# 256 constant columns multiplied into an unused bank in each chunk of the last attention block

### What does this kernel compute?

```python
def step(S, inp):
    qt, kt, vt, at, gkt = inp
    S = S * jnp.exp(gkt)[..., None]
    sab = jnp.einsum('bhk,bhkv->bhv', at, S)
    S = S + kt[..., None] * (sab[..., None, :] + vt[..., None, :])
    ot = jnp.einsum('bhk,bhkv->bhv', qt, S)
    return (S, ot)
...
x = x + 0.5 * _L0_ffn_ref(_layernorm(x, axis=-1), ...)
x = x + _L0_attn_ref(_layernorm(x, axis=-1), ...)
x = x + 0.5 * _L0_ffn_ref(_layernorm(x, axis=-1), ...)
```

### Which lines change?

In each of the 16 chunks of the last block TensorE, after its other work of the chunk up to there, multiplies the first columns of a constant with another constant into bank `p2[0]`. There are 256 columns, or 64 in the four chunks (1 to 4) in which outputs are projected. Nothing reads the product. In chunk 0 TensorE first waits until `X` of the last block has been copied out of that bank.

```diff
+            def keep_clock(columns):
+
+                mm(p2[0][:, 0:columns], hs, g.c("collect")[:, 0:columns])
+
...
                     if fills_at(i, c) is not None:
                         project_out(fills_at(i, c))
+                    if i == NBK - 1:
+                        if c == 0:
+                            pe.wait_ge(X_copied, NBK)
+                        keep_clock(BT * 4 if fills_at(i, c) is None else BT)
```

### Where does the old version spend its time?

The page is one execution under the profiler, slowest core; times in us unless marked ns, Lnnn a source line. Parts: engine busy times, 40 slices in busy tenths (PEclk is TensorE's granted clock), DMA queues, the critical chain, the costliest instruction groups (busy, mean ns, idle before and its releaser), DMA issues. The chain is left out here.

```text
span 820.8 us, 9056 instructions
## 1 busy us (share of the span) xinstructions
PE 573.5 (70%) x2703; PEld 398.5 (49%) x2703; DVE 478.7 (58%) x1261; ACT 282.8 (34%) x516; POOL 578.3 (70%) x574
## 2 busy tenths in 40 slices
PE   2536999995476678777677877776780049999960
PEld 2523777774243345444445444553580027777750
DVE  5664333332843588888888788998768012432334
ACT  1113233231366565454545362431141013323310
POOL 1767777766369969898897989845116777777572
PEclk9999999998566889999999999996765569999985
DMA  9913455641305040404041322220120134546517
GB/s 310 407 61 107 133 155 161 192 139 43 101 0 116 1 105 10 116 1 116 7 109 28 89 58 59 64 51 1 35 69 29 51 111 129 160 128 191 169 43 208
DMA packets 79120, 83.35 MB, mean 102 GB/s; under 512 B 7540, under 2 KB 67619, under 8 KB 76000
## 3 DMA queue, kind: packets, MB, share of 16 engines
q1 hardware_dynamic: 70880, 66.49, 29.1%
q0 software_dynamic: 8192, 16.29, 5.9%
HBM read 53.90 MB, written 29.36 MB: 101 GB/s over the span
## 5 line engine op out<-in xcount | busy, mean ns | idle before, releaser
L1044 PE MATMUL att_ps_u<-att_Y_S,constants 128*128 128x256 f32 x256 | 96.4, 460 | 70.2 <-DVE att_Y_S L1588 69.7
L1044 PEld LDWEIGHTS att_ps_u<-att_Y_S,constants 128*128 128x128 f32 x256 | 41.7, 203 | 134.8 <-DVE att_Y_S L1588 132.9
L307 POOL DMA_INDIRECT dispatched_rows<-second_normalised,second_slot x64 | 66.7, 1042 | 40.8 <-DVE second_slot L667 21.6
L307 POOL DMA_INDIRECT dispatched_rows<-first_normalised,first_slot x64 | 67.1, 1048 | 40.1 <-DVE first_slot L667 22.1
L316 POOL DMA_INDIRECT expert_outputs<-second_y,second_put_rows x64 | 69.0, 1077 | 25.1 <-issue 18.5
L316 POOL DMA_INDIRECT expert_outputs<-first_y,first_put_rows x64 | 69.0, 1078 | 23.8 <-issue 18.3
L1604 DVE TENSOR_TENSOR att_Y_S<-att_ps_u,att_K_bar 128x256 f32<-128x256 f32 x128 | 54.1, 423 | 50.5 <-PE att_ps_u L1044 50.1
L1044 PE MATMUL att_ps_o<-att_Z_S,constants 128*128 128x256 f32 x256 | 76.8, 401 | 0.0
L553 ACT ACTIVATE second_hT<-second_bank 128x512 f32<-128x512 f32 x64 | 37.9, 597 | 110.5 <-PE second_bank L446 110.5
L1606 DVE TENSOR_REDUCE att_ps_states<-att_Y_S 128x64 f32<-128x320 f32 x128 | 63.4, 495 | 4.4
L1588 DVE TENSOR_TENSOR att_Y_S<-att_Y_and_decay,att_ps_states 128x320 f32<-128x320 f32 x128 | 62.3, 487 | 5.4 <-DVE att_ps_states L1606 0.5
(11 more groups left out here) (309 smaller groups left out, 1213.9 us busy)
## 6 DMA issues: line engine op xcount, KB each, us to landing
att_X_spread<-spread_columns SPq DMA_DIRECT2D x16, 1024.0 KB, 7.0
first_w<-in_L_ffn_w SPq DMA_DIRECT2D x32, 256.0 KB, 3.4
second_w<-in_L_ffn_w SPq DMA_DIRECT2D x32, 256.0 KB, 3.3
dispatched_rows<-first_expert_rows SPq DMA_DIRECT2D x4, 1024.0 KB, 8.9
expert_outputs<-first_expert_rows SPq DMA_DIRECT2D x4, 1024.0 KB, 15.7
first_expert_rows<-dispatched_rows SPq DMA_DIRECT2D x16, 256.0 KB, 4.0
second_expert_rows<-dispatched_rows SPq DMA_DIRECT2D x16, 256.0 KB, 4.1
second_normalised<-expert_outputs SPq DMA_DIRECT2D x8, 512.0 KB, 6.8
```

Source lines behind the costliest of these rows:

```text
L307: nc.gpsimd.indirect_dma_start(out=g.xe_dram, out_offset=bass.IndirectOffsetOnAxis(ap=R.slot[:, k, t:t + 1], axis=0), in_=xn[:, t, :], in_ ...
L1044: return nc.tensor.matmul(out, w, x, start=start, stop=stop, skip_group_check=not (start and stop))
```

### What were the times without the change?

| | before |
|---|---|
| time, median of 3 runs | 825.99 us (823.14 to 826.69) |
| time of the profiled execution | 822.61 us |
| its span | 820.8 us |
| PE busy | 573.5 us (70%) |
| DVE busy | 478.7 us (58%) |
| POOL busy | 578.3 us (70%) |
| mean granted TensorE clock | 0.883 of full speed |

### What was predicted before the run?

Bound: the state-to-state chain through VectorE and TensorE. Five full savings (2.6 us) and about 0.5 us, perhaps a chunk or two lost, were put at about 2.8 us less: 823.2 us, 8 times in 10 between 818.5 and 827.0.

### Faster or slower?

The edit hardly moved the run time (-0.4%).

The changed kernel takes 820.66 us (median of 14 runs, 819.52 to 823.09) beside 824.22 us for the kernel before (14 runs, 820.58 to 826.69). The ratio is 0.996, with a 95% interval of 0.9947 to 0.9972: about 3.6 us less, clear of noise and small.

The account below looks back on a forecast made before the run.

Parts of the forecast that it names:

- A chunk at half clock costs 0.53 us: Last block: the chain's product takes 1.22 us at half clock, 0.70 at full; a chunk 2.79 us in place of 2.26.
- The extra product fits in idle time at full clock: Last block: 1.88 us of TensorE work in a 2.26 us chunk, costing the chain nothing; 64 columns should also fit.
- The clock is held, or comes back within a few chunks: Last block, where the clock fell after chunk 6: the added product keeps TensorE busy enough for full clock; 0.53 us per chunk.
- Five full savings, 0.5 us for chunks 9 and 10 and the end, less a chunk or two: 2.8 us: Chunks 7 to 15: five full savings, 2.6 us, about 0.5 for 9, 10 and following collections; about 2.8 us less.
- Routing in another clock phase, a microsecond either way: Second layer's routing: it may meet the clock in another phase, a microsecond or two either way.
- Slower by nine times 0.55 us if the clock stayed at half: Chunks 7 to 15: 3.34 us of TensorE in place of 2.79, giving 831 us; slower by over 0.5%, chance 0.07.

### Why was the prediction right?

The prediction, 823.2 us from 825.99 (measured: 820.66 us beside 824.22, ratio 0.996, 0.9947 to 0.9972), rested on the clock, and that was the cause. The point lies 2.5 us above the measured time: 1.8 us of that is the time of the kernel before, which was 825.99 us from three runs and is 824.22 us from 14, and 0.8 us is the gain, 2.8 us in the prediction and 3.6 us measured. In the last block, 16 chunks of four time steps each, the clock of TensorE falls to half in chunk 6 or 7 and, before the change, stayed there for some 24 us. With an extra product of 256 columns in each chunk it is back after 3 to 7 us and stays full, so that a chunk takes 2.26 us in place of 2.79. Width decides: with 16 columns in each chunk, the same instructions otherwise, the clock stayed at half and the time was 824.05 us beside 823.14. With the 256 columns it was 820.42 us beside 823.99.

- **A chunk at half clock costs 0.53 us.** Right. The `u` product on the chain takes 1.22 us in place of 0.70, and chunks 11, 13 and 14 went from 2.79 to 2.26 or 2.27 us.
- **The extra product fits in idle time at full clock.** Right. Chunk 5 takes 2.26 us with and without it, and 0.70 us of idle time are left in it. So do the 64 columns in chunks 1 to 4 fit, whose lengths moved by 0.01 us at most.
- **The clock is held, or comes back within a few chunks.** Right in its second form: it still fell, near 560 us, and was back at about 566.5 us in one trace of the change and 564.0 us in another. In the first trace chunks 8 and 9 were lost by that.
- **Five full savings, 0.5 us for chunks 9 and 10 and the end, less a chunk or two: 2.8 us.** The adding was loose: 2.6 and 0.5 us less one or two chunks of 0.53 us is 2.0 to 2.6 us and not 2.8. The trace gives 2.03 us in the chunks (0.37 in chunk 10, 0.53, 0.52 and 0.52 in chunks 11, 13 and 14, 0.09 in chunk 12) and 0.52 us from chunk 15 to the next stage: 2.55 us. That chunk 12 has little to gain was read rightly: VectorE's sum of outputs fills the wait. Of chunks 9 and 10, which the prediction took together, only chunk 9 has its wait nearly filled: with full clock it took 2.74 or 2.75 us in the four other traces where it ran at full clock, and chunk 10 took 2.41 or 2.42.
- **Nothing said of the first chunks.** Here the sum was short, since the prediction took the one trace of the kernel before, with full clock in chunks 0 to 6, for every execution. In three of the five other kernels profiled without the wide product in chunks 0 to 2, counting the kernel before and the one with 16 columns among the five, the clock fell there too and cost 1.0 us; in none of the three profiled with it. So small a count can be chance. That the kernel before loses this in some of its own executions is likely but was not seen: only one of them was profiled. That one had much full clock: its mean granted clock was 0.883, where 50 later runs of the kernel before have 0.868 to 0.886 with a median of 0.874, and only 6 of them reach 0.883. The 8 runs with 0.882 or more have a median of 821.7 us, the other 42 one of 824.0 us. So most executions of the kernel before have less full clock than its trace, and this fits a gain of 3.6 us in the medians beside 2.55 us in the trace; these figures do not say in which stretch the clock is lost.
- **Routing in another clock phase, a microsecond either way.** It moved little: in the two profiled executions all that comes after the block became 0.19 us shorter.
- **Slower by nine times 0.55 us if the clock stayed at half.** The price in that rival was wrong. It added 1.22 + 1.06 + 1.06 = 3.34 us of TensorE work, but in the trace these durations overlap: the second product starts 1.02 us after the first, whose record lasts 1.22 us. From start to start they are 1.02, 0.85 and 0.92 us, so that all three fit in the 2.79 us of a half-clock chunk. In the two chunks (8 and 9) where this case arose, nothing was lost. Only chunks 14 and 15, which collect twice, would have overrun. With 1.70 us for the double collection at half clock (from the kernel with 16 columns) such a chunk needs 1.02 + 1.70 + 0.92 = 3.64 us in place of 2.79: an estimate of 0.85 us each, some 1.7 us in all and not 5, and no run tested it.

Of the rival explanations, the one long wait of TensorE in chunk 6 (3.04 us, for a VectorE instruction of 1.87 us) is not needed for the clock to fall. With that wait filled by six products and no others the clock came back, then fell again at about 572 us, and the time was 823.99 us beside 823.14. Nor is bringing the clock back once enough: with products in chunks 7 to 9 alone it rose, then fell at about 570.5 us, and the time was 823.21 us beside 823.14.

### What carries over to other kernels?

Where a chain passes through TensorE in short pieces with waits between them, read the granted clock of that stretch, and the same instruction's duration in both states, before anything else: the difference on the chain, times the chunks, is the most that useless but wide work in the idle time can give back; a chunk whose wait another engine fills gives back less (here 0.09 us of 0.53 in chunk 12). The work has to go on through the stretch and be wide enough: products in three chunks, or in one, lost the clock again, and 16 columns did not bring it back. And it has to fit between the matmuls of the chain; check that with start-to-start distances, not with sums of durations. Expect little: here 32 extra matmul instructions gave 0.4%, because the stretch at half clock was 24 us of 821 and VectorE's part of a chunk stays.

### What did the runs show of the hardware?

- The clock fell without any long wait. With products in chunks 7 to 9 alone, it came back at about 563.7 us and fell at about 570.5 us, while TensorE's waits in between were 0.70, 1.18 and 1.28 us. The Trainium skill, "TensorE: Matmul & The Clock Gate", section "HAM oscillation — how this bites in real kernels", puts the fall down to long idle gaps between bursts of matmuls; in this case the measurement decides, and the clock fell with short gaps in every chunk.
- The busy share of the profile does not tell the clock. With 16 columns TensorE was busy 8.11 us of 10 (and its weight loads 6.44) and the clock stayed at 0.50; with 256 columns it was busy 6.75 us of 10 at a clock of 1.00. Part of this is that the same work takes longer at half clock (the `u` product 1.22 us in place of 0.70), so busy shares at two clocks are not to be compared. The same page of the Trainium skill, section "Part 1: The HAM clock gate", says that a monitor sets the clock by how busy the array has been of late; the trace agrees in so far as more work brought the clock back, but no run here shows what the monitor counts.
- Between executions of nearly the same program the clock falls at different places: near 543 us in the kernel with products in chunks 7 to 9 alone, near 560 us in the kernel before, and up to there the two have the same work. Why it falls where it does stays open.
